# Splitting a fifth chunk of the pair products into high and low parts, its remainder made by two DMAs

### Which function is being tuned?

```python
e = jnp.stack([tbl_0[ids[:, 0]], ..., tbl_32[ids[:, 32]]], axis=1)      # 1024 x 33 x 128
row, col = np.triu_indices(33, k=1)
inner = x[:, row] * x[:, col]                                           # 1024 x 528 x 128
fm = jax.nn.relu(jnp.einsum('bpd,ad->bpa', inner, attn_W) + attn_b)
scores = jnp.einsum('ba,bpa->bp', gnn_feature, fm)
attn = jax.nn.softmax(scores, axis=1)
attn_output = jnp.einsum('bp,bpd->bd', attn, inner) * 100.0
h = jnp.concatenate([gnn_feature, attn_output, gnn_feature], axis=1)
h = jnp.maximum(h @ W_top1 + b_top1, 0.0)
h = jnp.maximum(h @ W_top2 + b_top2, 0.0)
y = h @ W_top3
```

### What was edited?

Chunks 1 to 5 of a set are split instead of 2 to 5. `high` is now stored negated (ScalarE's copy with scale -1.0, 1760 columns instead of 1408), and the weights of the first two of the three products are negated to match. VectorE still makes 1408 columns of `low`, now by an addition. The last 352 columns of `low` are made by two DMAs: SyncE's queue copies those columns of `x` into `low`, and then GpSimd starts an accumulating DMA that adds the negated `high`. TensorE waits for that before chunk 5. `diag` becomes a ring of 16 sets, filled by SyncE's DMAs in parts of 8 sets for all tiles but the last; in the last tile VectorE and ScalarE fill it. GpSimd's gathers are issued one by one between its accumulating DMAs.

```diff
-    PLAIN = 2 * CHUNK
+    PLAIN = CHUNK
     SPLIT = 2 * HALF - PLAIN
+    BY_DVE = SPLIT - CHUNK
-    DIAG_FIRST = 2 * BSETS
-    DIAG_PIECES = 2 * GROUPS
+    DIAG_RING, DIAG_PART = 4 * BSETS, 2 * BSETS
+    DIAG_PARTS = TSETS // DIAG_PART
...
         @block.sync
+            def copy_end(s):
+
+                sp.wait_ge(product_ready, formed(s))
+                if s >= SPLIT_RING + WHOLE:
+                    sp.wait_ge(main_done, 2 * (s - SPLIT_RING) + 2)
+                sp.dma_start(low[:, s % SPLIT_RING, BY_DVE:SPLIT].bitcast(fp32),
+                             x[:, s % X_RING, PLAIN + BY_DVE:2 * HALF]).then_inc(end_copied[s % SPLIT_RING], 16)
+
+            def fill_diag(T, part):
+
+                sp.wait_ge(weights_turned, T + 1)
+                wait(sp, final_filled, TBLOCKS * T + 2 * (part - 1))
+                for g in range(GROUPS):
+                    q, at = slice(TSETS * g, TSETS * (g + 1)), DIAG_PART * (part % 2)
+                    sp.dma_start(diag[q, at:at + DIAG_PART, g, :],
+                                 normed_t[q, DIAG_PART * part:DIAG_PART * (part + 1), :]).then_inc(
+                                     diag_filled[part % 2], 16)
...
         @block.gpsimd
+            def end_remainder(s):
+
+                pool.wait_ge(end_copied[s % SPLIT_RING], 16 * split_uses(s))
+                pool.wait_ge(high_made, split(s))
+                nc.gpsimd.dma_start(out=low[:, s % SPLIT_RING, BY_DVE:SPLIT].bitcast(fp32),
+                                    in_=high[:, s % SPLIT_RING, BY_DVE:SPLIT].bitcast(fp32),
+                                    accum_op=ALU.add).then_inc(end_made[s % SPLIT_RING], 16)
...
+            for s in range(WHOLE, SETS):
+                end_remainder(s)
+                if (s + 2) % BSETS == 0 and s + 2 < SETS:
+                    set_columns((s + 2) // BSETS)
+
+                for ahead in (2 * s + 4, 2 * s + 5) if s < WHOLE + BSETS else (s + 10,):
+                    n = ahead // BSETS
+                    if n < BLOCKS:
+
+                        wait(pool, final_filled, n - EMB_RING + 1)
+                        gather_set(ahead, gathered[n % EMB_SEMS])
...
         @block.vector
-                nc.vector.tensor_tensor(low[:, s % SPLIT_RING, :], x[:, s % X_RING, PLAIN:2 * HALF],
-                                        high[:, s % SPLIT_RING, :].bitcast(fp32), ALU.subtract).then_inc(low_made, 1)
+                nc.vector.tensor_tensor(low[:, s % SPLIT_RING, 0:BY_DVE], x[:, s % X_RING, PLAIN:PLAIN + BY_DVE],
+                                        high[:, s % SPLIT_RING, 0:BY_DVE].bitcast(fp32), ALU.add).then_inc(
+                                            low_made, 1)
...
         @block.scalar
-                nc.scalar.activation(high[:, s % SPLIT_RING, :], x[:, s % X_RING, PLAIN:2 * HALF], ACT.Copy).then_inc(
-                    high_made, 1)
+                nc.scalar.activation(high[:, s % SPLIT_RING, :], x[:, s % X_RING, PLAIN:2 * HALF], ACT.Copy,
+                                     scale=-1.0).then_inc(high_made, 1)
...
-                diag_pieces(e)
...
         @block.tensor
-                nc.tensor.matmul(to, attn_w_high[:, :], h, start=True, stop=False)
-                nc.tensor.matmul(to, attn_w_low[:, :], h, start=False, stop=False)
+                nc.tensor.matmul(to, minus_w_high[:, :], h, start=True, stop=False)
+                nc.tensor.matmul(to, minus_w_low[:, :], h, start=False, stop=False)
                 return nc.tensor.matmul(to, attn_w_high[:, :], l, start=False, stop=True)
...
-                whole = 3 if s < WHOLE else 2
+                whole = 3 if s < WHOLE else 1
...
-                    last = passes(s, 2, main_psum[:, at + 2, 0:CHUNK])
+                    for c in range(1, 3):
+                        last = passes(s, c, main_psum[:, at + c, 0:CHUNK])
...
                 for c in range(3):
+                    if c == 2:
+                        pe.wait_ge(end_made[s % SPLIT_RING], 16 * split_uses(s))
                     last = passes(s, 3 + c, main_psum[:, at + c, 0:CHUNK])
```

More of the change, by code:

```diff
@@ L38, in dlrm_tower_kernel @@
     CHUNK = HALF // 3
-    PLAIN = 2 * CHUNK
+    PLAIN = CHUNK
     SPLIT = 2 * HALF - PLAIN
+    BY_DVE = SPLIT - CHUNK
     X_RING, SPLIT_RING, FM_RING = 3, 3, 3
     FIELD_RING, EMB_RING, EMB_SEMS = 12, 13, 4
-    GATHER_AHEAD = 3
     WHOLE = 2
@@ L76, in dlrm_tower_kernel @@
         normed_t = sb("normed_t", [P, TSETS, FIELDS])
-        diag = sb("diag", [P, TSETS, GROUPS, FIELDS])
+        diag = sb("diag", [P, DIAG_RING, GROUPS, FIELDS])
         weighted = sb("weighted", [P, BROWS, FIELDS])
@@ L83, in dlrm_tower_kernel @@
         attn_w_high = sb("attn_w_high", [P, GNN], fp32r)
-        attn_w_low = sb("attn_w_low", [P, GNN], fp32r)
+        minus_w_high = sb("minus_w_high", [P, GNN], fp32r)
+        minus_w_low = sb("minus_w_low", [P, GNN], fp32r)
         attn_bias = sb("attn_bias", [P, 1])
@@ L129, in dlrm_tower_kernel @@
         low_made = sem("low_made")
+        end_copied = [sem(f"end_copied{n}") for n in range(SPLIT_RING)]
+        end_made = [sem(f"end_made{n}") for n in range(SPLIT_RING)]
         main_done = sem("main_done")
@@ L141, in dlrm_tower_kernel @@
         weights_turned = sem("weights_turned")
+        diag_filled = [sem(f"diag_filled{n}") for n in range(2)]
         diag_ready = sem("diag_ready")
@@ L199, in dlrm_tower_kernel @@
         TOWER_BANKS = 3
-        TOWER_DIAG = 3
+        TOWER_DIAG = (3, 5, 7, 8)
         def final_banks(n):
@@ L212, in split, with split_uses @@
             return s - WHOLE + 1
+        def split_uses(s):
+            return len(range(WHOLE + (s - WHOLE) % SPLIT_RING, s + 1, SPLIT_RING))
         def wait(eng, semaphore, value):
@@ L233, in _ @@
             sp.dma_start(gnn[:, :], gnn_t).then_inc(gnn_loaded, 16)
+            def copy_end(s):
[12 more added lines that the diff above has]
+                                     diag_filled[part % 2], 16)
+            for s in range(WHOLE, 2 * BSETS):
+                copy_end(s)
             block_landed(sp, 1)
@@ L239, in _ @@
             sp.dma_start(b2[:, :], b_top2).then_inc(tower_loaded, 16)
+            for s in range(2 * BSETS, SETS):
+                copy_end(s)
+                T, t = s // TSETS - 1, s % TSETS
+                if T >= 0 and t == 6:
+                    fill_diag(T, 0)
+                elif T >= 0 and t > DIAG_PART and t % DIAG_PART == 1:
+                    fill_diag(T, t // DIAG_PART)
             flat = out.rearrange("b o -> o b")
@@ L255, in gather_set @@
                         landed, 16)
[L257 to L261, removed]
             def gather_last(T):
@@ L292, in _ @@
                 gather_set(v, first_gathered[v])
-            gather_block(1)
+            for v in range(BSETS):
+                gather_set(BSETS + v, gathered[1])
             pool.wait_ge(ident_zeroed, 2)
@@ L297, in _ @@
             set_columns(0)
[L298 to L312, removed]
+            for s in range(WHOLE, SETS):
[7 more added lines that the diff above has]
+                        gather_set(ahead, gathered[n % EMB_SEMS])
+                if s % TSETS == 2 * BSETS and s // TSETS + 1 < TILES:
+                    gather_last(s // TSETS + 1)
+                if s == 3 * BSETS:
+                    nc.gpsimd.memset(weights[:, :], 0.0).then_inc(cleared, 1)
+                elif s == 4 * BSETS:
+                    nc.gpsimd.memset(normed[:, :, :], 0.0).then_inc(cleared, 1)
+                elif s == 5 * BSETS:
+                    nc.gpsimd.memset(diag[:, :, :, :], 0.0).then_inc(cleared, 1)
         @block.vector
@@ L337, in product @@
                         dve.wait_ge(low_made, split(s - X_RING))
+                        dve.wait_ge(end_copied[(s - X_RING) % SPLIT_RING], 16 * split_uses(s - X_RING))
                 row = FIELD_RING * BROWS * WRAPPED
@@ L396, in softmax_turn @@
                 dve.wait_ge(normed_ready, NORM_OPS * (T + 1))
-                wait(dve, diag_ready, DIAG_PIECES * T)
+                for part in (DIAG_PARTS - 2, DIAG_PARTS - 1):
+                    wait(dve, diag_filled[part % 2], 16 * GROUPS * DIAG_PARTS // 2 * T)
                 nc.vector.transpose(normed_t[:, :, :].rearrange("p t i -> p i t"), normed[:, :, :]).then_inc(
@@ L410, in _ @@
             dve.wait_ge(attn_w_split, 1)
-            nc.vector.tensor_tensor(attn_w_low[:, :], attn_w[:, :], attn_w_high[:, :].bitcast(fp32),
+            nc.vector.tensor_tensor(minus_w_low[:, :], attn_w_high[:, :].bitcast(fp32), attn_w[:, :],
                                     ALU.subtract).then_inc(attn_w_split, 1)
+            nc.vector.tensor_scalar(minus_w_high[:, :], attn_w_high[:, :].bitcast(fp32), -1.0, None,
+                                    ALU.mult).then_inc(attn_w_split, 1)
             wrap_first()
@@ L447, in _ @@
             dve.wait_ge(weights_turned, TILES)
-            dve.wait_ge(final_filled, TBLOCKS * T)
+            dve.wait_ge(final_filled, TBLOCKS * T - 2)
```

(28 more changed lines are left out.)

### What does the profiler show before the change?

One profiled execution on the slowest core, in us unless ns is written; L12 is line 12 of the kernel. 1 busy time (PEld: TensorE's weight loads), 2 busy tenths in 40 slices (PEclk: granted clock), 3 DMA queues, 4 the chain that ended last, 5 costly groups with the idle time before them and its releaser, 6 DMA issues.

```text
span 1224.2 us, 22298 instructions
## 1 busy us (share of the span) xinstructions
PE 1211.8 (99%) x9124; PEld 916.4 (75%) x9124; DVE 1095.1 (89%) x689; ACT 1016.8 (83%) x1093; POOL 508.4 (42%) x400
## 2 busy tenths in 40 slices
PE   8999999999999999999999999999999999999999
PEld 6777777777777777777777777777777777777766
DVE  6998899999989999999999989999999989999953
ACT  5888898888898889888898888888889888998762
POOL 8874533343443354343353343443353443342000
DMA  3000000000000000000000000000000000000000
GB/s 95 25 24 17 18 12 14 14 18 14 17 18 14 14 18 16 14 18 14 14 20 14 14 18 10 21 18 13 16 18 14 16 18 12 16 18 10 1 1 1
DMA packets 10638, 20.78 MB, mean 17 GB/s; under 512 B 5029, under 2 KB 5802, under 8 KB 10538
## 3 DMA queue, kind: packets, MB, share of 16 engines
q0 software_dynamic: 8448, 17.32, 5.4%
q1 hardware_dynamic: 1946, 2.05, 0.5%
q10 hardware_dynamic: 144, 0.00, 0.0%
HBM read 19.34 MB, written 0.00 MB: 16 GB/s over the span
## 4 chain that ended last, share of the span: by engine, by line
PE 92%; ACT 5%; issue 1%; DVE 1%; DMA 0%; POOL 0%; ACTq 0%; DVEq 0%
PE main_psum L625 24%; PE scores_psum L664 19%; PE main_psum L615 15%; PE main_psum L617 12%; PE main_psum L616 12%; PE main_psum L681 4%; ACT fm L478 3%; PE main_psum L695 2%; PE main_psum L762 2%; ACT high L486 1%; DVE low L355 1%; ACT normed L536 1%; PE scores_psum L681 0%; DMA emb<-table,index 0%; DVE x L348 0%
## 5 line engine op out<-in xcount | busy, mean ns | idle before, releaser
L478 ACT ACTIVATE fm<-main_psum,attn_bias 128x1056 f32<-128x1056 f32 x512 | 581.6, 1139 | 158.5 <-PE main_psum L617 155.7
L252 POOL DMA_INDIRECT emb<-table,index x256 | 389.4, 1521 | 563.3 <-PE main_psum L681 502.3
L348 DVE TENSOR_TENSOR x<-fields 128x2112 f32<-128x2112 f32 (+1 forms) x257 | 601.8, 2343 | 0.7 <-ACT fields L502 0.6
L355 DVE TENSOR_TENSOR low<-x,high 128x1408 fp32r<-128x1408 f32 x254 | 412.0, 1622 | 89.7 <-ACT high L486 89.5
L615 PE MATMUL main_psum<-high,attn_w_high 128*128 128x352 f32 x1016 | 413.5, 407 | 7.2 <-ACT fm L478 5.9
L625 PE MATMUL main_psum<-x,attn_w 128*128 128x352 f32 x1028 | 355.3, 468 | 0.1
L486 ACT ACTIVATE high<-x 128x1408 fp32r<-128x1408 f32 x254 | 349.7, 1377 | 2.4 <-DVE x L348 2.4
L617 PE MATMUL main_psum<-low,attn_w_high 128*128 128x352 f32 x1016 | 328.4, 323 | 0.0
L616 PE MATMUL main_psum<-high,attn_w_low 128*128 128x352 f32 x1016 | 327.7, 323 | 0.0
L615 PEld LDWEIGHTS main_psum<-high,attn_w_high 128*128 128x128 f32 x1016 | 191.1, 188 | 95.9 <-ACT fm L478 36.0
L664 PE MATMUL scores_psum<-fm,gnn_col 128*32 128x264 f32 x4096 | 254.4, 389 | 0.0
(11 more groups left out here) (66 smaller groups left out, 334.6 us busy)
## 6 DMA issues: line engine op xcount, KB each, us to landing
emb<-table,index POOLq DMA_INDIRECT x256, 3.1
w<-w_top SPq DMA_DIRECT2D x1, 768.0 KB, 4.7
gnn<-gnn_t SPq DMA_DIRECT2D x1, 512.0 KB, 3.3
w<-w_top SPq DMA_DIRECT2D x1, 512.0 KB, 5.6
weighted<-ids_cols SPq DMA_DIRECT2D x1, 132.0 KB, 2.3
last_emb<-table,index POOLq DMA_INDIRECT x8, 4.1
attn_w<-attn_w_t SPq DMA_DIRECT2D x1, 64.0 KB, 2.0
out<-result SPq DMA_DIRECT2D x4, 0.9 KB
```

Of the source, the lines that this page charges most:

```text
L252: nc.gpsimd.indirect_dma_start(out=emb[:, n % EMB_RING, v, :], out_offset=None, in_=table, in_offset=bass.IndirectOffsetOnAxis(ap=index[:, ...
L348: nc.vector.tensor_tensor(to.rearrange("p (g k i) -> p g k i", g=rows, k=SHIFTS), left, right, ALU.mult).then_inc(product_ready, 1)
L355: nc.vector.tensor_tensor(low[:, s % SPLIT_RING, :], x[:, s % X_RING, PLAIN:2 * HALF], high[:, s % SPLIT_RING, :].bitcast(fp32), ALU.subtr ...
L478: nc.scalar.activation(fm[:, s % FM_RING, HALF * part:HALF * (part + 1)].rearrange("p (c n) -> p c n", c=3), main_psum[:, at:at + 3, 0:CHU ...
```

### How fast was the old version?

| | |
|---|---|
| median of 3 runs | 1226.04 us (1225.9 to 1226.29) |
| the profiled execution, its time and its span | 1225.99 us, 1224.2 us |
| mean granted TensorE clock | 1.000 |
| TensorE matmuls busy | 99% |
| VectorE busy | 89% |
| ScalarE busy | 83% |
| GpSimd busy | 42% |
| DMA, mean rate | 17 GB/s |
| chain that ended last | PE 92%, ACT 5%, DVE 1%, issue 1% |

### What did the forecast say?

TensorE was taken to bound the kernel, busy 1211.8 us of 1224.2. From 1226, 27 us came off its stream and 8 us of waits were added, giving 1207 us, range 1198 to 1240.

### Faster or slower?

The kernel now needs 0.65% less time.

The changed kernel takes 1217.71 us (median of 4, 1217.69 to 1219.13) against 1225.99 us: a ratio of 0.9935, 95% interval 0.9923 to 0.9948, so 8.3 us or 0.65% faster. 27 us were expected off TensorE's stream and 19 as the outcome. Page of the kernel after: busy time of each engine, groups of instructions, and DMA issues.

A forecast was written before the change was run, and what follows sets the result against it.

The forecast's parts named there:

- The saving on TensorE: First half of a set: a split chunk costs 0.48 us, a plain one 0.59; 0.11 each in 254 sets, about 27 us.
- I put 8 us on that: TensorE's waits for the relu that frees a bank and for the remainder after softmax take back 8 us of the gain.
- The term for softmax: After softmax, TensorE waits for the remainder; this shares one 8 us allowance with the waits for the relu.
- 91% busy and no limit: VectorE's remainder keeps 1408 columns, so its 1095.1 us stay and become 91% of a span of 1206.
- two relus in a pair of sets: ScalarE has two copies and two relus of 1.14 us per pair, 0.48 us longer, while TensorE is 0.22 us faster.
- Roughly 5 us ... should meet: Between high part and last chunk of an odd set, copy and accumulating DMA fit roughly 5 us, with GpSimd's 1.5 us issue.
- ScalarE's longer copy: Copy of the high part grows from 1408 to 1760 columns: about 0.24 us more each, 61 us in all.
- Taking the fill of the weights off ScalarE: Most of the weights' fill leaves ScalarE, which gives about 33 us back against the longer copy's 61.
- The way to slower: GpSimd: 3.0 us per accumulating DMA makes 1270 us of work; last chunks wait, about 1285 us; slower overall 0.23.

### Why was the prediction too optimistic, and where it was right?

The main cause of the measured outcome: TensorE's stream became about 27 us shorter, and 19 of them were given back, most where the chain through VectorE and ScalarE had no slack left at the seven tile boundaries (about 10 us) and in one DMA stall early on (about 4 us). With the weights loaded earlier, ScalarE's copy cut back and VectorE's remainder shortened together, the changed kernel took 1200.9 us instead of 1217.7.

- **The saving on TensorE was right.** A plain chunk against a split one was put at 0.11 us a set. Half A, the first three of a set's six chunks, went from 1.66 to 1.56 us, and a pair of sets between the softmaxes from 8.47 to 8.26.
- **The step that failed is "I put 8 us on that", for all waits.** Measured against the full saving of 0.21 us a pair, a tile boundary (the three pairs around a softmax) lost 0.82 + 3 x 0.21 = 1.45 us, 10.2 in seven. The first tile lost 3.63 + 15 x 0.21 = 6.8 us, 4.3 of them in the pair with the DMA stall, and the start 0.7. That makes about 18, where 8 were put. The 8 were worked out from no row. The measured time lies inside the range of 1198 to 1240 all the same, and the direction was right.
- **The term for softmax named the right place and was too small.** TensorE's two waits for the relu at a boundary grew from 0.22 and 0.51 to 0.77 and 1.32 us. With ScalarE's copy cut back alone a boundary became 0.7 us shorter, with VectorE's remainder cut alone 0.7 as well, with both (and the early weights, which leave a boundary at 28.50 us) 1.7. VectorE's load had not changed, and the prediction counted it as 91% busy and no limit; but it is a link of the same chain (running maximum, exponential, relu, TensorE). That a faster TensorE left it no room to catch up is the reading of these runs; VectorE's work was not cut in the kernel before.
- **The first tile was not looked at.** Over most of it TensorE needs only 17.1 to 17.3 us for two pairs, while ScalarE's work in them became 17.05 us: eight relus of 1.14, four copies of 1.67 and 1.25 for a block's `fields`. The prediction counted two relus in a pair of sets, where there are four. With the copy cut back, ten pairs fell from 85.7 to 84.9 us (86.9 in the kernel before). An average busy share of 87% hid it.
- **"Roughly 5 us ... should meet" held with few exceptions, one of them costly.** Without both DMAs from the sixth set on the kernel took 5.1 us less, nearly all of it in the first tile: one accumulating DMA took 7.0 us beside 1.3 MB of weights, TensorE idled 2.46 us and ran 3.3 us at a clock of 0.50. The change itself had put those loads there, at 39 us, behind its copies in SyncE's order; in the kernel before they are issued from 21 us on. With them moved back to 21 us the changed kernel took 3.3 us less. The prediction priced the new DMAs against GpSimd's time and never asked what else would be moving.
- **ScalarE's longer copy was put a fifth too low.** Forecast 0.24 us for 352 more columns, measured 1671 - 1377 = 294 ns, so 75 us in all and not 61. The slope had been taken from a relu and a copy, which have different fixed costs: 1139 and 1377 ns less 0.835 ns a column leave about 0.26 and 0.20 us (estimates). The Trainium skill ("ScalarE: Activation LUTs", Step-by-step: what each stage is for) gives 0.833 ns per element of a row, and the trace agrees: 294 / 352 = 0.835.
- **Taking the fill of the weights off ScalarE probably mattered more than its 33 us of busy time suggest.** In the kernel before, with the fill kept and 0.27 us more per set on ScalarE, the time was 1237.1 us, 11.1 more. ScalarE's busy time was 1054.5 us there, about the 1056.4 of the changed kernel, and 7.5 of the 11.1 us came in the pairs with the fill. The change with the fill left on ScalarE was not run.
- **The way to slower did not come.** It needed 3.0 us of GpSimd for each accumulating DMA; 947 ns were measured, and GpSimd ended at 71%. What it left out is that a gather grew from 1.5 to 2.1 us.

### What carries over to other kernels?

Shortening the busiest engine's stream pays in full only where the other engines of its loop have slack, so work out each stage's load per iteration on every engine (first tile, ordinary, boundary) and not the busy share of the span. A chain that alternates between two engines loses to either of them; a cut on one gives back only its part. Before a DMA is put into the inner loop, look up every bulk load that will run beside it, also those that the new order of a queue moves, and put such a load where little waits.

### What did the runs show of the hardware?

- GpSimd's time for a gather rose from a mean of 1521 to 2145 ns when copying and accumulating DMAs ran beside it, and was 1642 ns with those left out. The chain that ended last runs through GpSimd's gathers up to 40.7 us and once more from 769 to 779 us, and not elsewhere. Why a gather takes longer was not tried.
- Accumulating cost the DMA engines more than copying the same 176 KB. Page after, by queue (packets, MB, share of 16 engines):

```profile
q0 software_dynamic: 45024, 63.11, 29.6%
q1 hardware_dynamic: 68986, 51.63, 13.4%
```

  Less what the queues carried before (5.4% and 0.5%), the accumulations took 24.2% of the engines' span and SyncE's copies with the fills of `diag` 12.9%, for nearly the same bytes. Packet by packet, the 32512 packets of 1408 bytes took a mean of 141 ns on GpSimd's queue and 62 on SyncE's. The Trainium skill ("DMA: Bandwidth & Descriptors", SWDGE vs HWDGE vs iDMA) says that a DMA that accumulates must be issued from GpSimd; all of them were here, and no run tries another engine.
